# Projection stage of a transformer layer: norm shifts moved from VectorE to GpSimd, the last residuals and casts from GpSimd to VectorE

**Trace summary.** How to read it: one execution, slowest core, us unless ns; L and a number is a source line. 1 busy time by engine, 2 the same in 40 slices (tenths; PEclk the granted TensorE clock), 3 DMA queues, 4 the chain that set the end, 5 groups by cost and what they waited for, 6 DMA issues and landing times. The chain is left out here.

```text
span 2627.8 us, 46130 instructions; the slowest of 8 cores (2614.6 to 2627.8 us)
## 1 busy us (share of the span) xinstructions
PE 2302.0 (88%) x14634; PEld 1033.6 (39%) x14634; DVE 1848.4 (70%) x2541; ACT 1768.7 (67%) x1828; POOL 617.2 (23%) x555
## 2 busy tenths in 40 slices
PE   5988998888885989999889999999988788999996
PEld 2433443333233434444334444444432343444442
DVE  5578876787787888878846455555546868788882
ACT  2289997888845865565121999999995677556531
POOL 1100002333355012323631000000003601143344
PEclk9999998999987999999989999999999899999997
DMA  8634443453533211212355000000012331122202
GB/s 171 124 119 125 142 145 121 137 173 137 189 136 136 106 42 63 94 53 73 93 166 111 14 18 18 16 16 18 18 49 91 141 130 49 57 72 80 82 33 80
DMA packets 78691, 238.82 MB, mean 91 GB/s; under 512 B 8064, under 2 KB 20480, under 8 KB 78208
## 3 DMA queue, kind: packets, MB, share of 16 engines
q0 software_dynamic: 43776, 126.36, 16.0%
q1 hardware_dynamic: 34688, 109.51, 12.7%
HBM read 210.94 MB, written 42.21 MB: 96 GB/s over the span
## 5 line engine op out<-in xcount | busy, mean ns | idle before, releaser
L801 ACT ACTIVATE s_pt<-psc,s_bnd 128x1024 bf16<-128x1024 f32 x1024 | 1056.3, 1126 | 111.5 <-PE psc L477 105.4
L500 PE MATMUL psa<-s_pt,s_vsb 64*128 64x512 bf16 x4056 | 668.3, 382 | 60.3 <-DVE s_ivfm L700 50.7
L1221 PE MATMUL psc<-s_w2q,s_gact 128*128 128x512 fp8e4 x2048 | 460.9, 385 | 23.4 <-ACT s_fsb L1444 16.4
L477 PE MATMUL psc<-s_qk 64*128 64x512 bf16 x2048 | 409.6, 383 | 27.7 <-ACT s_pt L801 17.8
L1454 ACT ACTIVATE s_gact<-s_hb,cb_sb,cw_sb 128x512 bf16<-128x512 bf16 x256 | 187.5, 803 | 278.7 <-DVE s_hb L1288 278.7
L414 PE MATMUL psb<-s_xn,s_xqfm 64*128 64x512 bf16 x1752 | 350.2, 381 | 25.1 <-DVE s_bnd L664 25.0
L500 PEld LDWEIGHTS psa<-s_pt,s_vsb 64*128 64x128 bf16 x4056 | 188.0, 94 | 340.7 <-issue 310.3
L1499 POOL CAST s_gact<-s_yi 128x1024 bf16<-128x1024 int16 x128 | 183.3, 1459 | 544.6 <-DVE s_yi L1352 544.6
L1221 PEld LDWEIGHTS psc<-s_w2q,s_gact 128*128 128x128 bf16 x2048 | 202.6, 99 | 273.5 <-issue 40.0
L1186 PE MATMUL psa<-s_xqfm,s_w1g 128*128 128x512 bf16 x1024 | 241.6, 388 | 18.1 <-DVE s_sgb L1344 8.8
L1186 PE MATMUL psb<-s_xqfm,s_w1g 128*128 128x512 bf16 x1024 | 234.0, 379 | 7.0 <-DVE s_m L1255 7.0
(11 more groups left out here) (128 smaller groups left out, 2754.0 us busy)
## 6 DMA issues: line engine op xcount, KB each, us to landing
s_wst<-w_t POOLq DMA_DIRECT2D x64, 1024.0 KB, 6.9
s_w1g<-w1q SPq DMA_DIRECT2D x64, 512.0 KB, 3.2
s_wst<-x SPq DMA_DIRECT2D x32, 512.0 KB, 4.2
s_ivfm<-sums SPq DMA_DIRECT2D x128, 128.0 KB, 3.0
s_xb<-x SPq DMA_DIRECT2D x32, 512.0 KB, 4.1
x2scr<-s_xb SPq DMA_DIRECT2D x32, 512.0 KB, 2.7
s_x2b<-x2scr POOLq DMA_DIRECT2D x16, 1024.0 KB, 5.2
out<-s_x2b POOLq DMA_DIRECT2D x32, 512.0 KB, 3.8
```

Of the source, the lines that this page charges most:

```text
L477: ins = t_.matmul(scp[t % 2][:, h * 512:(h + 1) * 512], kbuf(p)[r, kt * 128:kt * 128 + 128], qbuf(p)[r, qb * 512:qb * 512 + 512], start=Tr ...
L500: ins = t_.matmul(acc[:, h * 512:(h + 1) * 512], v_weights(t, h, rows), exps(t)[rows, h * 512:(h + 1) * 512], start=(kt == 0 and r == 0), ...
L801: a.activation(exps(t), scp[t % 2][:], AF.Exp, bias=small(p, 13)).then_inc(ex)
L1221: ins = t.matmul(fps[:, f0:f0 + 512], gact[:, g0:g0 + 128], w2q[:, c * D + nb * 512:c * D + (nb + 1) * 512], start=(c == 0), stop=(c == HC ...
```

**Old kernel.**

| | us |
|---|---|
| median of 3 runs | 2685.25 |
| lowest, highest | 2632.05, 2862.41 |
| the profiled execution | 2629.77 |
| its span (slowest core) | 2627.8 |
| busy in the span: TensorE, VectorE | 2302.0 (88%), 1848.4 (70%) |
| busy in the span: ScalarE, GpSimd | 1768.7 (67%), 617.2 (23%) |

**Reference program.**

```python
# x: 16 x 2048 x 1024, 16 heads of 64, hidden size 4096
x = x + layernorm(attention(layernorm(x)))      # attention ends in  att @ wo.T + bo
x = x + layernorm(ffn(layernorm(x)))
# ffn: quantise the rows to int8 by their largest magnitude, ternary w1, depthwise conv of 3,
#      silu, quantise again, ternary w2
```

**Patch.** Both shifts are formed on GpSimd, each right behind its power, as a tensor_scalar in place of VectorE's scalar_tensor_tensor. The residual of tiles 14 and 15 and the cast of tiles 13 to 15 are done on VectorE. The results are the same quantities, with the same semaphores.

```diff
 def vector(v):
+        def residual(k):
+            v.wait_ge(y1, k + 1)
+            v.wait_ge(x_in[k % 4], 16 * (k // 4 + 1))
+            v.tensor_tensor(xbuf(k), xbuf(k), half(yq, k), ALU.add).then_inc(x2d)
+
+        def cast(k):
+            v.wait_ge(rnd, k + 1)
+            v.wait_ge(tr, k - 1)
+            v.wait_ge(cst, k)
+            v.tensor_copy(half(xqt, k), half(qi, k)).then_inc(cst)
...
-            if 2 <= i <= NT + 1:
-                k = i - 2
-                v.wait_ge(pwb, k + 1)
-                v.scalar_tensor_tensor(col(k, 36), col(k, 32), -1.0, col(k, 35),
-                                       ALU.mult, ALU.mult).then_inc(shb)
             if 3 <= i <= NT + 2:
                 bound(i - 3)
-            if i < NT:
-                v.wait_ge(pwa, i + 1)
-                v.scalar_tensor_tensor(col(i, 16), col(i, 12), -1.0, col(i, 15),
-                                       ALU.mult, ALU.mult).then_inc(sha)
+            if NT - 3 <= i - 4 < NT:
+                cast(i - 4)
             if i == 0:
                 before.last_outputs(v)
             if 1 <= i <= NT:
-                v.wait_ge(x2d, i)
+                v.wait_ge(x2d, min(i, NT - 2))
+                if i - 1 >= NT - 2:
+                    residual(i - 1)
+                    v.wait_ge(x2d, i)
                 stats(xbuf(i - 1), i - 1, 20, stb)
...
 def gpsimd(g):
-        for i in range(NT + 4):
-            if 1 <= i <= NT:
+        for i in range(NT + 1):
+            if 1 <= i <= NT - 2:
                 k = i - 1
                 g.wait_ge(y1, k + 1)
...
                 g.tensor_tensor(col(i, 15), col(i, 14), sb["nhalf"][:, 0:1],
                                 ALU.pow).then_inc(pwa)
-            if i >= 4:
+                g.wait_ge(pwa, i + 1)
+                g.tensor_scalar(col(i, 16), col(i, 12), col(i, 15), -1.0,
+                                ALU.mult, ALU.mult).then_inc(sha)
+            if 4 <= i < NT + 1:
                 k = i - 4
                 g.wait_ge(rnd, k + 1)
...
                 g.tensor_tensor(col(k, 35), col(k, 34), sb["nhalf"][:, 0:1],
                                 ALU.pow).then_inc(pwb)
+                g.wait_ge(pwb, k + 1)
+                g.tensor_scalar(col(k, 36), col(k, 32), col(k, 35), -1.0,
+                                ALU.mult, ALU.mult).then_inc(shb)
```

**Forecast.** No engine was taken as full; a ring through GpSimd and VectorE sets the projection stage's pace. 20 us from the tiles and 7 from the tails make 27, of which 25 kept, from 2632: 2607 us, range 2588 to 2645.

**Effect.** The edit saved 1.1% of the run time.

The changed kernel takes 0.9894 of the time before, 95% interval [0.9866, 0.9923], so it is about 28 us (20 to 35) faster: 2601.45, 2605.24 and 2606.26 us against 2632.05 and 2632.22. (The medians over all executions, 2640.17 and 2658.73 us, hold some in which the cores of one die ran at a lower clock, and say nothing of the change.) The mean span of the eight cores went from 2620.8 to 2593.5 us.

What follows compares the result with a forecast made beforehand.

Steps and rivals of the forecast that it cites:

- The pace of the tiles: Projection stage: with both shifts off VectorE, 0.77 us less per tile, some 13 tiles in each of two stages, 20 us.
- GpSimd's own order: Projection stage after the change: residual, cast, two powers, two shifts, 5.6 us, about 5.85 with waits, become the limit.
- the shift on GpSimd: Each of the two shifts per tile was estimated at the 0.55 us of a power, as no row shows it.
- The end of the stage: Stage tails: last residual about 1.2 us on VectorE, statistics right behind, casts there; some 3.5 us off each, 7 us together.
- The way to the other side: Projection stage: a GpSimd shift takes 1.5 us, the tile interval becomes 7.75 us, the kernel about 2654 us despite shorter tails.

**Why the prediction was right, and where its terms were off.**

**The main cause.** The gain comes from the second norm's shift: a scalar_tensor_tensor on one column per partition that took 0.16 us at its shortest and 1.21 us in the median, since VectorE was held until GpSimd's residual add had ended. Nearly all of them, 240 of 256 on the eight cores, took over 0.3 us, and each of these ended within 0.022 us of a residual or an int16-to-bf16 cast on GpSimd. Everything behind it in VectorE's order (largest magnitude, bound, the other shift, second statistics) came that much later, and GpSimd's next step waited for those statistics. With both shifts written as tensor_scalar, which reads one tensor and takes the power as a scalar operand, left where they were on VectorE, the shift took 0.21 us in every tile and the kernel 0.9916 of the time before [0.9899, 0.9932]. So the form of the instruction causes the hold; that the second tensor in SBUF is what counts in the form is argued, as no run varied that alone. With the shifts on GpSimd, as in the change, and nothing else changed, it took 0.9888 [0.9874, 0.9903], all of the whole change's 0.9894 [0.9866, 0.9923].

The Trainium skill states such a rule on its page "SBUF — State Buffer", section "Who interferes with whom": a VectorE instruction with two SBUF inputs contends with a GpSimd instruction that reads SBUF, and one with a single SBUF input outside the two-port modes does not. The traces agree: the shift with two inputs took 1.21 us and the tensor_scalar 0.21 us in the same place, and reductions and statistics of one input keep their 1.22 and 0.70 us beside the residual. In which mode the tensor_scalar ran, no run shows.

**The pace of the tiles, right in kind, mis-sized.** A tile follows the one before through a ring: statistics on VectorE, power and shift on GpSimd, then GpSimd's residual, then VectorE's next statistics. The prediction had the time from one tile to the next fall from 6.62 us to 5.85, with GpSimd's own order as the new limit, for 20 us. It fell to 5.42 us, and over the fifteen intervals of both stages 25.3 us went out (102.7 + 100.8 to 88.3 + 89.9 us, means of the cores). That is 0.84 us an interval on the mean, though the median fell by 1.19: the first interval of a stage stayed at about 8 us or more, and a scaling of 0.75 us that VectorE does in every fourth tile, which did not lengthen the interval before (6.61 us), now makes it 6.0. The mis-sized term is the shift on GpSimd: put at 0.55 us, the time of a power, it took 0.27 with 0.17 of waiting. So GpSimd's order takes about 5.2 us a tile (5.42 less the 0.19 us in which it waits for VectorE). VectorE has no gap left: first statistics 1.82, bound 1.72 and second statistics 1.88 us, each to the start of the next, make the 5.42. The limit is VectorE's order, by a little, and not GpSimd's as forecast. The kernel with both shifts left on VectorE as tensor_scalar agrees: its median interval is 5.66 us, 0.24 more, which is what the two shifts take there (0.13 and 0.12 us to the start of the next instruction), and GpSimd there waits 1.25 us in a tile for VectorE's statistics.

**The end of the stage, wrong in its reason.** The prediction had the last residual done faster on VectorE, its statistics right behind it, and the casts faster too, which was to take 3.5 us from each stage's end, 7 us together. The ends became shorter by 0.8 and 0.4 us. The statistics do follow the residual at once (2077.17 to 2077.27), but the step that failed is the residual's own start: its wait for VectorE's earlier work was put at nothing. With the last residuals and casts alone on VectorE the kernel stayed at 0.9999 [0.9988, 1.0010]. The operations are faster there, 1.23 against 2.34 us and 0.43 against 1.04, but the end of the stage is a chain in VectorE's order: the last residual waited 4.4 us for its turn in that kernel and 2.83 us in the whole change, where on GpSimd, with the shifts alone moved, it waits 0.5. What does shorten the end is the moved shift. Before, the shift took 2.25 us beside the residual on the tile before the last and 0.90 us beside the cast on the last:

```profile
2097.72 2.34 POOL L1008 TENSOR_TENSOR s_xb<-s_xb,s_yq 128x1024 f32<-128x1024 f32 x1
2097.82 2.25 DVE L954 SCALAR_TENSOR_TENSOR s_p4st<-s_p4st 128x1 f32<-128x1 f32 x1 [0.80 <-POOL s_p4st L1022]
...
2104.17 1.04 POOL L1018 CAST s_xqt<-s_qi 128x1024 bf16<-128x1024 int16 x1
2104.32 0.90 DVE L954 SCALAR_TENSOR_TENSOR s_p4st<-s_p4st 128x1 f32<-128x1 f32 x1
```

With the shifts alone moved the end takes 16.0 us in place of 18.2, and the work moved to VectorE gives 1.4 to 1.7 us of that back. That is 3 us of the kernel's time, which its intervals do not resolve.

**The sum.** 25 us were kept of 20 + 7; measured are about 28, of which 26.5 lie in the stages: 25.3 in the pace of the tiles and 1.2 in the ends. The total came out near because one term was 5 us too small and the other 6 too large: the mechanism of the pace was right, but that the forecast of 2607 us lies so close to the measured 2601 to 2606 us is partly luck.

**The way to the other side** was a shift on GpSimd of 1.5 us, which would have made the kernel slower; the shift took 0.27.

**What to carry to other kernels.**

When a tiny VectorE instruction shows a duration that is far above its least one, compare its end with GpSimd's rows. If both end together again and again, and the instruction reads two tensors from SBUF, it is probably held: try a form with one tensor and a scalar operand in the same place. Here that alone gave 22 of the 28 us, without any work moved to GpSimd. Do not look for the hold in idle time, as it is counted as busy. Judge a move to a faster engine at the end of a stage by when that engine's program order reaches the instruction, not by its duration. Test each part of a combined change alone, since the part that does nothing hides behind the one that works.

**What the runs showed of the hardware that was not expected.**

- A hold lasts until the GpSimd instruction under way ends, however little the held one has to do: the same one-column shift ended with a residual of 2.35 us and with a cast of 1.04 us.
- The residual add on VectorE, which also reads two tensors from SBUF, took 1.42 us in the changed kernel, where it began within GpSimd's cast (2075.75, cast until 2076.09), and 1.23 us with the residuals and casts alone moved, where no GpSimd instruction ran beside it. On all eight cores these adds lie between 1.41 and 1.42 us, and between 1.22 and 1.23 us.
- On GpSimd a multiply of one column by a scalar column took 0.27 us, half of a power on the same column (0.55 us).
